# Attention scores of the wide layers as 64-row matmuls in the two row halves of the array

### Which function is being tuned?

```python
# wide layer: B = 16, HW = T = 128, C = 128, context width 256, HEADS = 16, HEAD_DIM = 64
q = hidden_states @ Wq
k = encoder_hidden_states @ Wk
v = encoder_hidden_states @ Wv
# each reshaped to (B, HEADS, tokens, HEAD_DIM)
logits = jnp.einsum('bhqd,bhkd->bhqk', q, k) * scale
logits = logits + col_bias[None, None, :, :]
probs = jax.nn.softmax(logits, axis=-1)
out = jnp.einsum('bhqk,bhkd->bhqd', probs, v)
out = out @ Wo + bo + residual
```

### What does the change do?

Keys of the wide layers are stored without the zeros, and each head's scores are a matmul of its own on 64 partitions: 64 rows, 128 stationary columns, 128 streamed columns. The two heads of a pair sit in the two row halves of the array and write to two different PSUM banks, so the scores of both slots (both batches) are made together in the even slot, and they wait until both banks are free. The order of a slot's four blocks in a bank, and with it the order in probsT, changes: a bank now holds one parity of heads for both batches. The copies of the keys out of PSUM become one instruction instead of two on ScalarE and on VectorE. The narrow layer gets key buffers of its own, cleared once at the start.

```diff
-        k_h, k_l = sb("k_h", [P, PAIRS, 2, GT], F32R), sb("k_l", [P, PAIRS, 2, GT], F32R)
+        k_h, k_l = sb("k_h", [P, PAIRS, GT], F32R), sb("k_l", [P, PAIRS, GT], F32R)
+        nkz_h, nkz_l = sb("nkz_h", [P, 2, KV, GT], F32R), sb("nkz_l", [P, 2, KV, GT], F32R)
...
-            for k in (k_h, k_l):
-                clear(k[64:128, :, 0, :])
-                clear(k[0:64, :, 1, :])
+            for k in (nkz_h, nkz_l):
+                clear(k[:, :, :, :])
...
             def scores_wide(n, s, u):
-                jj, b = u // 2, u % 2
-                wait(pe, exp_done, n - 1)
-                if b == 0:
-                    for part in (k_hi, k_lo, q_hi, q_lo):
-                        wait(pe, part, 4 * s + jj + 1)
+                if u % 2:
+                    return
+                jj = u // 2
+                wait(pe, exp_done, n)
+                for part in (k_hi, k_lo, q_hi, q_lo):
+                    wait(pe, part, 4 * s + jj + 1)
                 for p in range(2):
-                    pair, tok = 2 * jj + p, slice(b * T, (b + 1) * T)
-                    mm = three(ps_s[u % 2][:, p * 2 * T:(p + 1) * 2 * T].rearrange("p (h t) -> p h t", h=2),
-                               (q_h[:, pair, tok], q_l[:, pair, tok]),
-                               (k_h[:, pair, :, tok], k_l[:, pair, :, tok]), True, True)
-                mm.then_inc(scores_ready, 1)
+                    for b in range(GB):
+                        pair, tok, i = 2 * jj + p, slice(b * T, (b + 1) * T), 2 * p + b
+                        for j, (q, k) in enumerate(((q_h, k_l), (q_l, k_h), (q_h, k_h))):
+                            for half in range(2):
+                                rows = slice(64 * half, 64 * half + 64)
+                                mm = pe.matmul(ps_s[half][:, i * T:(i + 1) * T], q[rows, pair, tok],
+                                               k[rows, pair, tok], start=j == 0, stop=j == 2,
+                                               skip_group_check=True)
+                                if i == 3 and j == 2:
+                                    mm.then_inc(scores_ready, 1)
...
-                                           v_sb[:, b, at:at + HD], probsT[:, b, h, :], start=True, stop=True)
+                                           v_sb[:, b, at:at + HD], probsT[:, half, 2 * p + b, :], start=True,
+                                           stop=True)
...
             def k_upper(s, jj):
                 wait(act, k_ready, 4 * s + jj + 1)
-                src = ps_k[:, :].rearrange("p (a t) -> p a t", a=2)
-                for half in range(2):
-                    rows = slice(64 * half, 64 * half + 64)
-                    last = act.activation(k_h[rows, 2 * jj:2 * jj + 2, half, :], src[rows], ACT.Copy)
-                last.then_inc(k_hi, 1)
+                act.activation(k_h[:, 2 * jj:2 * jj + 2, :], ps_k[:, :].rearrange("p (a t) -> p a t", a=2),
+                               ACT.Copy).then_inc(k_hi, 1)
...
             def k_lower(s, jj):
                 wait(dve, k_hi, 4 * s + jj + 1)
-                src = ps_k[:, :].rearrange("p (a t) -> p a t", a=2)
-                for half in range(2):
-                    rows = slice(64 * half, 64 * half + 64)
-                    pair = slice(2 * jj, 2 * jj + 2)
-                    last = dve.tensor_tensor(k_l[rows, pair, half, :], src[rows],
-                                             k_h[rows, pair, half, :].bitcast(F32), ALU.subtract)
-                last.then_inc(k_lo, 1)
+                pair = slice(2 * jj, 2 * jj + 2)
+                dve.tensor_tensor(k_l[:, pair, :], ps_k[:, :].rearrange("p (a t) -> p a t", a=2),
+                                  k_h[:, pair, :].bitcast(F32), ALU.subtract).then_inc(k_lo, 1)
```

More of the change, by code:

```diff
@@ L105, in build_program @@
         ctx_raw = [v_sb[:].rearrange("p b n -> p (b n)"), probs[:].rearrange("p r h t -> p (r h t)")]
-        k_hf, k_lf = (k[:].rearrange("p a s t -> p (a s t)") for k in (k_h, k_l))
         q_hf, q_lf = (q[:].rearrange("p a t -> p (a t)") for q in (q_h, q_l))
[L109 to L112, removed]
+        nk_h, nk_l = ([k[:, e, :, :] for e in range(2)] for k in (nkz_h, nkz_l))
         nq_h, nq_l = ([q[:, e * REP * GT:(e + 1) * REP * GT].rearrange("p (r t) -> p r t", r=REP)
@@ L443, in squares @@
                 pool.tensor_tensor(sq[:, step_cols(g)], xg, xg, ALU.mult).then_inc(sq_ready, 1)
[L445 to L449, removed]
             def steps(first, last, with_squares=False):
@@ L456, in steps @@
                             squares(t, t - (G + 1))
[L458 to L465, removed]
-            steps(0, G + 1)
[L468 to L476, removed]
+            steps(0, G + 1)
+            steps(G + 1, NARROW_AT + 1, with_squares=True)
+            steps(NARROW_AT + 1, 4 * G)
         @block.tensor
@@ L779, in _ @@
             pe.wait_ge(setup_lo, 8)
-            pe.wait_ge(k_cleared, 4)
             pe.wait_ge(bias_ready, 1)
@@ L928, in step @@
                 e_next = 0 if cur == "wide" else 1 - e
-                clears = {NARROW_AT - 1: {"nk": (0, 6)}, NARROW_AT: {"nk": (0, 8)}, LAST_AT - 1: {"k": (0, 10)},
-                          LAST_AT: {"k": (3, 12)}}.get(t, {}) if known else {}
+                clears = {"nk": (0, 2)} if known and t == NARROW_AT - 1 else {}
                 for u in range(SLOTS):
```

### What did one profiled run look like?

The page is one execution under the profiler, slowest core; times in us unless marked ns, Lnnn a source line. Parts: engine busy times, 40 slices in busy tenths (PEclk is TensorE's granted clock), DMA queues, the critical chain, the costliest instruction groups (busy, mean ns, idle before and its releaser), DMA issues.

```text
span 944.9 us, 25761 instructions
## 1 busy us (share of the span) xinstructions
PE 907.6 (96%) x7745; PEld 817.7 (87%) x7745; DVE 784.8 (83%) x2926; ACT 702.8 (74%) x2707; POOL 286.5 (30%) x284
## 2 busy tenths in 40 slices
PE   5899999999999999999999889999999999999996
PEld 4799999999999999999999767777799999999995
DVE  6898888888999888888887888889888888888884
ACT  5787777777888777777777788788887777777773
POOL 3122222222222222222323444443442222222221
PEclk9999999999999999999999999999999999999998
DMA  8210000000121000000012100010100100000000
GB/s 258 62 29 24 22 11 11 22 22 26 59 87 35 12 12 22 22 16 13 15 56 69 45 24 24 24 44 23 46 24 13 29 27 14 17 28 28 11 18 12
DMA packets 51967, 32.06 MB, mean 34 GB/s; under 512 B 3424, under 2 KB 50112, under 8 KB 51904
## 3 DMA queue, kind: packets, MB, share of 16 engines
q1 hardware_dynamic: 51680, 31.21, 11.2%
q10 hardware_dynamic: 224, 0.05, 0.0%
HBM read 13.42 MB, written 1.05 MB: 15 GB/s over the span
## 4 chain that ended last, share of the span: by engine, by line
PE 59%; DVE 26%; issue 8%; ACT 6%; DMA 0%; DVEq 0%; ACTq 0%
PE ps_t L605 9%; PE ps_o L619 7%; ACT probs L890 5%; DVE ps_s L1139 5%; DVE k_l L1095 5%; DVE probsT L1155 4%; PE ps_s L484 4%; PE ps_s L486 4%; PE ps_s L485 4%; PE ps_v L485 3%; PE ps_v L484 3%; PE ps_v L486 3%; PE ps_k L485 3%; PE ps_k L484 3%; PE ps_k L486 3%
## 5 line engine op out<-in xcount | busy, mean ns | idle before, releaser
L890 ACT ACTIVATE probs<-ps_s,nmax 128x128 f32<-128x128 f32 x1024 | 362.2, 368 | 212.5 <-DVE nmax L1139 185.2
L436 POOL TENSOR_TENSOR probs<-probs,rden 128x512 f32<-128x512 f32 x256 | 266.3, 1040 | 643.9 <-DVE rden L1150 643.9
L1139 DVE CUSTOM_DVE_ANT_0 ps_s<-ps_s,bias 128x128 f32<-128x128 f32 x768 | 200.3, 323 | 83.2 <-issue 80.4
L890 ACT ACTIVATION_READ_ACCUMULATOR probs<-ps_s,nmax 128x1 f32 x1024 | 210.1, 205 | 0.0
L1155 DVE COPY probsT<-ps_t 128x512 f32<-128x512 f32 x256 | 175.2, 684 | 16.6 <-PE ps_t L605 14.8
L605 PE MATMUL ps_t<-ident,probs 128*128 128x128 f32 x1024 | 162.8, 282 | 1.3 <-DVE probsT L1155 1.2
L484 PE MATMUL ps_s<-k_l,q_h 128*128 128x256 f32 (+1 forms) x448 | 137.2, 306 | 6.5 <-DVE c_l L1042 2.7
L605 PEld LDWEIGHTS ps_t<-ident,probs 128*128 128x128 f32 x1024 | 113.5, 142 | 32.2 <-issue 24.9
L486 PE MATMUL ps_s<-k_h,q_h 128*128 128x256 f32 (+1 forms) x448 | 134.3, 300 | 0.0
L485 PE MATMUL ps_s<-k_h,q_l 128*128 128x256 f32 (+1 forms) x448 | 134.2, 300 | 0.0
L1095 DVE TENSOR_TENSOR k_l<-ps_k,k_h 64x512 fp32r<-64x512 f32 x192 | 131.3, 684 | 1.3
(11 more groups left out here) (146 smaller groups left out, 1897.0 us busy)
## 6 DMA issues: line engine op xcount, KB each, us to landing
cv_h<-c_h SPq DMA_DIRECT2D x64, 128.0 KB, 2.2
cv_l<-c_l SPq DMA_DIRECT2D x64, 128.0 KB, 2.2
w_raw<-in_wv SPq DMA_DIRECT2D x6, 512.0 KB, 4.1
w_raw<-in_wk SPq DMA_DIRECT2D x11, 256.0 KB, 2.7
wo_raw<-in_wo SPq DMA_DIRECT2D x12, 128.0 KB, 2.1
w_raw<-in_wq SPq DMA_DIRECT2D x11, 128.0 KB, 3.0
v_sb<-in_ctx_in SPq DMA_DIRECT2D x2, 512.0 KB, 5.4
sq<-in_x SPq DMA_DIRECT2D x4, 256.0 KB, 6.5
```

The costliest lines, as they stand in the source:

```text
L436: pool.tensor_tensor(p, p, rden[:, ring, :].unsqueeze(2).to_broadcast([P, 4, T]), ALU.mult)\
L890: last = act.activation(probs[:, u % 4, h, :], ps_s[u % 2][:, h * T:(h + 1) * T], ACT.Exp, scale=scale, bias=nmax[:, u % 4, h:h + 1], accu ...
L1139: last = dve.tensor_tensor_reduce(sc, sc, bias[:, layer, :], 1.0, FAR, ALU.add, ALU.min, nmax[:, u % 4, h:h + 1])
```

### How long did it take before?

| What | Value |
|---|---|
| time, median of 3 | 946.68 us |
| span of the profiled execution | 944.9 us |
| TensorE matmul busy | 907.6 us (96%) |
| VectorE busy | 784.8 us (83%) |
| ScalarE busy | 702.8 us (74%) |
| GpSimd busy | 286.5 us (30%) |
| 290 to 540 us: TensorE busy, granted clock | 247.33 of 250 us, 0.99 |
| VectorE k_l copies (L1095), 64x512 | x192, 684 ns each |
| ScalarE k_h copies (L842), 64x512 | x192, 592 ns each |

### Faster or slower?

The kernel now needs 2.8% more time.

The changed kernel takes 972.92 us (median of 5 runs, 970.37 to 975.82) against 946.68 us before (median of 5 as well, 946.32 to 948.41): ratio 1.0279, 95% interval 1.0261 to 1.0296. It is 26.2 us slower. The span of its profiled execution is 968.5 us, 23.6 us above the one before; this execution (970.37 us) was the fastest of the five. TensorE's granted clock was 1.00 from 40 to 290 us in both kernels and 0.99 against 1.00 from 290 to 540 us, so the clock does not explain the difference.

The account below looks back on a forecast made before the run. TensorE was taken to set the wide layers' pace; per pair of slots, 0.12 us saved against about 0.2 us of shape change, net about +0.08 us, times 96 = +8 us: 956 us, range 928 to 1045 us.

Parts of the forecast that it names:

- The halves side by side: Wide-layer scores: both row halves run together, loads included, 12 pairs x 0.11 = 1.32 us instead of 1.44 us.
- What fewer columns buy: Score matmuls: 128-column products start 0.11 us apart, 256-column ones 0.12 us; 0.12 us saved per pair of slots.
- The price of the shape change: Scores enter and leave a split shape once per pair of slots: 0.09 us lost per change, about 0.2 us together.
- No new wait: Even-slot scores: odd slot's exponentials end near 412.39, next scores start at 412.86, so waiting for both banks costs nothing.
- The merged copies gain nothing: Key copies: merging takes half of 1.38 us from VectorE and 1.18 us from ScalarE, but neither ends the wait; no gain.
- The other side: Wide-layer scores: halves fully side by side, shape changes hidden, 0.12 us x 96 = 12 us saved, 935 us; chance of faster 0.33.

### Why was the prediction wrong?

The forecast was slower, 956 us with 928 to 1045 us; measured were 972.9 us. The direction was right, and so was the main mechanism, a shape change that costs more than the narrower products save. The size was off by a factor of nearly three (+9 us forecast, +26 us measured): the cost of the shape change was taken too small, and a wait that was put at nothing took 7 us. The main cause of the outcome is the change of array shape around each block of scores. With the same order, banks, waits and copies, but 12 full-array products of 128 columns in place of the 24 of 64 rows, the kernel took 943.5 us against 972.9 us: 29 us for 96 blocks, 0.31 us each. The timelines show these 0.31 us as 0.19 us at the entry, 0.09 us at the exit and 0.03 us in the transposes behind it. (Heads are not kept apart in that form, so it is a measuring aid and not a kernel to use.)

**The halves side by side, right.** The prediction took 12 pairs at 0.11 us. Two matmuls of 64 rows in the two row halves did go out every 0.11 us in the changed kernel, loads included.

**What fewer columns buy, right, and now shown why.** The prediction read that a 128-column product is hardly cheaper than a 256-column one (0.11 against 0.12 us) and gave 0.12 us per pair of slots. With full-array products in the changed schedule, a steady pair of slots took mostly 7.62 us, 7.63 us on average, against 7.73 before: 0.10 to 0.11 us. The loads are the reason. With 64 instead of 128 stationary columns in half of the products, these pairs came 0.06 us apart and the kernel took 945.1 us; with 64 streamed columns in all of them they still came 0.11 us apart, and it took 975.1 us. The old products with their zeros streamed for 0.12 us, which the load of 128 columns nearly filled anyway; the zeros cost next to nothing.

The Trainium skill, "TensorE: Matmul & The Clock Gate", section "LDWEIGHTS (loading the stationary operand)", says the same: load time goes by the stationary columns and not by the rows. An estimate by its formula is 107 ns for 128 columns and 53 ns for 64. The traces agree, with 0.11 us for 128 columns, of 64 rows and of 128 alike, and 0.06 us for 64.

**The price of the shape change, the step that failed by its size.** The prediction took 0.09 us per change from one gap, that ahead of the context product, and two changes as "about 0.2 us". An entry is more than the gap ahead of its first matmul: in the changed kernel the second pair also came 0.16 us after the first instead of 0.11, where the full-array form had its second product after 0.07 us, and the transposes after the exit were slower (0.41 against 0.38 us). The whole is 0.31 us. Net of the 0.11 us saved that is 0.20 us, 19 us over 96 pairs of slots, where +0.08 us and 8 us had been forecast.

The Trainium skill, "TensorEngine Tiling (Array Packing)", section "Key Properties", states that a change of tiling mode drains TensorE. The traces agree for the change of rows: each half-array block was entered and left after 0.20 us or more; the same block in the full-array shape was entered after 0.11 to 0.14 us in 80 of the 86 cases without a wait, and left after 0.11 or 0.12 us in 94 of 96. A change from 128 to 64 stationary columns inside the half-array block came 0.12 us after the pair ahead, with no such cost.

**No new wait, the second step that failed.** The prediction saw 0.47 us between the odd slot's exponentials and the next scores and expected the joint wait for both banks to cost nothing. In the steady steps of the changed kernel that held. Timeline of ScalarE there, last exponential of the odd slot, ended by its read at 408.43 (the scores start at 408.89):

```profile
407.97 0.37 ACT L867 ACTIVATE probs<-ps_s,nmax 128x128 f32<-128x128 f32 x1
408.22 0.21 ACT L867 ACTIVATION_READ_ACCUMULATOR probs<-ps_s,nmax 128x1 f32 x1
```

But the slack was read from one steady pair of slots. In eight pairs the scores of the wide layers waited for exponentials, 7.2 us in all, where none had waited before. The largest is at 42.44 us, in the first step, where ScalarE and VectorE also split weights:

```profile
42.44 0.33 PE L561 MATMUL ps_s<-k_l,q_h 64*128 64x128 f32 x2 [1.71 <-ACT probs L867]
```

So 19 us of shape change net of columns and 7 us of waits make the 26 us. The two profiled executions are 23.6 us apart; there the first scores also start 1.7 us earlier (26.50 instead of 28.21 us), and TensorE waits 1.3 us less for the low part of the keys (1.5 instead of 2.8 us), so the terms add up to 23.4 us.

**The merged copies gain nothing, wrong as soon as the joint wait is there.** The prediction gave the merging of the key copies, one instruction instead of two on each of ScalarE and VectorE, no gain, as neither ended the wait of the scores. With the key copies back in two instructions on both engines, the changed kernel took 1013.8 us instead of 972.9 us, and the scores waited 34.0 us in 50 places. When, in the kernel before, whose copies are in two, only the scores of both slots were moved together behind one wait for both banks, with their full-array products of 256 columns, the time was 961.6 us, +15 us. The prediction judged the copies by the old order, in which the scores of an odd slot had a bank of their own to go to. Why the split copies cost 41 us here and the joint wait only 15 us on the old kernel with the same copies wasn't separated. What differs is that there the two slots' blocks end one after the other, so the even slot's minima start half a block earlier; that this is the reason is not shown.

**The other side.** The strongest way to faster (935 us) needed the shape changes hidden. They weren't. Even without them, the kernel took 943.5 us, 0.35% below the one before (ratio 0.9965, 0.9944 to 0.9985): the same 7.2 us of waits took most of the 10 us that the columns saved.

### What carries over to other kernels?

In these runs a matmul of float32r operands cost the larger of its stream and its load. With 128 stationary columns, 64 and 128 streamed ones came 0.11 us apart, 256 came 0.12 us and 512 came 0.23 us apart; with 64 stationary and 128 streamed ones it was 0.06 us. So cutting zeros out of the streamed operand pays only as far as the stationary load lies below the stream (here 0.12 to 0.11 us). Count entries into another array shape as a cost of their own, 0.3 us per block here, and read it from the start before the block to well behind it; a shape change for each 1.3 us of score products ate three times what the columns gave. Whoever ties two buffers to one wait makes the work between their two consumers part of the path, so the slack must be read in the worst step, not in a steady one.

### What did the runs show of the hardware that was not expected?

- Loads of 128 columns for the two row halves overlapped fully: 24 loads and matmuls of 64 rows took as long from pair to pair, 0.11 us, as 12 full ones from one to the next.
- An entry into the half-array shape costs more after transposes. With the block of scores cut in two, it was 0.59 us from the start of four transposes to the first half-array product, where a full-array product followed them after 0.35 to 0.41 us.
- An engine that is idle for a quarter of the span can still hold the path. With the key copies in two instructions, 0.70 us more of VectorE work per pair of slots (1.38 instead of 0.68 us) and 0.58 us more on ScalarE cost 0.43 us per pair of slots (40.9 us / 96), though VectorE was busy for only 73% of the span with them merged and 77% with them in two.
